# A state-space stack on eight cores: TensorE runs on a cleared tile ahead of the first load, chunk 0's normalisation root is taken apart from chunk 1's, and three operations of the first chunk go to VectorE

## The chip, the cores and the metric

The kernel runs on the eight cores of one Trainium2 chip. Every core computes a whole batch element through the first stages and a quarter of its tokens in the last ones, and no core talks to another. The metric is the time of the slowest core in microseconds. A profiled execution gives for each core the span from its first to its last instruction; the rows below are those of the slowest one, core 5.

## The reference, cut to what matters

```
def _L0_attn_a_ref(x, norm_w, W_in, conv_w, conv_b, W_x, W_dt, b_dt, A_log, D, W_out):
    for i in range(4):
        h = x * rsqrt(mean(x * x) + EPS) * norm_w[i]
        xi, z = split(h @ W_in[i].T)
        xc = silu(conv_b[i] + sum(pad(xi)[k:k + L] * conv_w[i][:, k] for k in range(4)))
        delta, Bm, Cm = split(xc @ W_x[i].T)
        delta = softplus(delta @ W_dt[i].T + b_dt[i])
        deltaA = exp(delta[..., None] * -exp(A_log[i]))
        BX = (delta * xc)[..., None] * Bm[:, :, None, :]
        _, hs = associative_scan(combine, (deltaA, BX), axis=1)
        y = einsum('bldn,bln->bld', hs, Cm) + D[i] * xc
        x = x + (y * silu(z)) @ W_out[i].T
    return x

x = x + _L0_attn_a_ref(_layernorm(x), ...)      # 2 x 1024 tokens of 128, inner width 256, 16 states
x = x + _L0_ffn_ref(_layernorm(x), ...)         # 8 experts, top 2
x = x + _L0_attn_b_ref(_layernorm(x), ...)      # linear attention
x = x + _L0_ffn_ref(_layernorm(x), ...)
```

The change touches only the state-space part `_L0_attn_a_ref`, and of it only what comes ahead of the first scan: the outer layernorm, the first layer's root-mean-square norm, its convolution, its softplus and the product u = delta * xc.

## The kernel before

Channels lie on the 128 partitions, tokens along the row. The 1024 tokens are two chunks of T = 512, so the four layers are eight chunk passes (kk = 0 to 7), each of 16 states. A state is one step: ScalarE writes exp(delta * A) to PSUM (`m_a_ps`), GpSimd (POOL) multiplies u by the broadcast row of B (`m_bx`), VectorE (DVE) runs the two halves of the scan (`m_h`) and for 11 of the 16 states the product with C (`m_pd`), GpSimd does the other 5 products (`m_pq`), and TensorE (PE) adds the products up in `m_y_ps` and spreads C over the partitions (`m_c_ps`). What each engine does in which step is written out by hand in `PE_ORDER`, `ACT_ORDER`, `DVE_ORDER` and `POOL_ORDER`; during the steps of a pass, the pieces named in them ("hn", "conv", "softplus" and so on) prepare the next one. Engines only meet through semaphores, and each takes its own instructions strictly in the written order.

For pass 0 there is nothing to hide the preparation under. It runs as a prologue:

- TensorE multiplies x by 1/128 (`ln_mean`, L208), VectorE centers (`ln_center`, L249), ScalarE squares, TensorE sums the squares of both chunks (`token_means`, L181) into eight columns of PSUM. VectorE adds epsilon (`root_input`, L195), GpSimd raises to the power -1/2 (`root_power`, L201), TensorE spreads the four roots of chunk 0 over the partitions (`spread_tokens`, L188) and VectorE scales: this is `m_hn` (L1288). `first_rms` folds the layer's own norm into the root of the layernorm; `ln_y` is the layernorm's root and is needed for the residual stream only.
- GpSimd multiplies the convolution taps into the input weights (`fold`, `m_weff`, L1414) when three loads of `s.wp` have landed. TensorE does the convolution: for each half of the 256 channels four taps, each a float32 matmul of 512 columns that shows as two records (L1056). ScalarE's tanh of a half (L1171) starts when its four taps are done.
- After the silu, the x and dt projections and the first half of the softplus, ScalarE has `m_ey` = exp(-|v|) and `m_up` = 1 + ey (it lies in the tile `m_sg`). Then `m_dd` = 1 - up on ScalarE ("kept", L1198), `m_dd` += ey on GpSimd ("lost", L1407), log on ScalarE, and on VectorE "floor" (L1303) and "delta" (L1308). GpSimd makes u (L1426) and begins the stream of `m_bx`. TensorE makes z (L1063), ScalarE its tanh (L1177), VectorE the gate (L1298).
- `rest_of_norm` on VectorE comes last before the first scan: two scalings of the residual stream (`ln_scale`, L268). TensorE's `prime` (L1094) waits for them, since `m_y_ps` lies in the banks `ln_ps` of the norm, and the first `m_c_ps` stands behind `prime` in TensorE's order.

## Time and profile before

| | us |
|---|---|
| median of 3 timed runs (lowest to highest) | 758.84 (758.73 to 759.98) |
| the profiled execution's own time | 766.12 |
| its span on the slowest core, core 5 | 763.2 |
| spans of cores 0 to 3 | 752.6, 752.4, 752.5, 752.3 |
| spans of cores 4 to 7 | 760.0, 763.2, 752.7, 746.7 |
| first scan begins, core 5 | 51.75 |
| busy on core 5: TensorE, VectorE, GpSimd, ScalarE | 646.6, 616.7, 572.9, 436.8 |

Time lies outside the span too: 766.12 against 763.2. A row of a timeline says when a group of instructions starts, how long it takes, its engine and line, output and inputs, how many, and in square brackets how long the engine sat idle before it and who released it. "issue" is time in which the engine waited for nothing that the profile shows.

### The profile page before, as it was taken

Reading aid. Unit: us, or ns where it says so; the run is one execution under the profiler, and the core shown is the slowest. Engines: PE = TensorE matmul, PEld = TensorE weight load, DVE = VectorE, ACT = ScalarE, POOL = GpSimd, SP = SyncE. Lnnn points to the kernel's source line nnn. Section 1 sums busy time; section 2 is a strip of 40 time slices with the busy share of each in tenths; the row PEclk is TensorE's granted clock in tenths of the full one; section 3 lists DMA queues with packets and bytes.
Section 4 is the critical chain, followed back from the end, with each engine's and each line's share of the span. In section 5 each row is a group of like instructions: output and inputs, shape, how many; then the busy total and the mean of one; then the engine's idle time right before and its main releaser. Section 6 shows DMA issues by size and latency. Waiting matters only on the chain. (4 is left out here: it accounts for less than half of the span.)

```text
span 763.2 us, 6658 instructions; the slowest of 8 cores (746.7 to 763.2 us)
## 1 busy us (share of the span) xinstructions
PE 646.6 (85%) x1950; PEld 341.1 (45%) x1950; DVE 616.7 (81%) x632; ACT 436.8 (57%) x698; POOL 572.9 (75%) x276
## 2 busy tenths in 40 slices
PE   4749998898897898998988998754995999989888
PEld 2313334333333333433433433321573777668677
DVE  1049999999999999899999999879638688657355
ACT  1354764674684594495485585342533777539276
POOL 3077999999999999799999899487244789712056
PEclk8957999999999998899999999869877999988579
DMA  5045446325236222426331642210000100000000
GB/s 161 13 119 106 81 80 182 75 80 139 71 82 195 69 86 73 141 78 162 95 87 42 164 95 96 71 55 27 27 1 27 56 28 0 2 29 2 0 1 7
DMA packets 30408, 55.48 MB, mean 73 GB/s; under 512 B 4748, under 2 KB 6156, under 8 KB 30372
## 3 DMA queue, kind: packets, MB, share of 16 engines
q1 hardware_dynamic: 29508, 53.80, 26.3%
q10 hardware_dynamic: 864, 1.26, 0.6%
q8 instruction: 15, 0.25, 0.1%
q14 instruction: 21, 0.17, 0.1%
HBM read 54.39 MB, written 0.66 MB: 72 GB/s over the span
## 5 line engine op out<-in xcount | busy, mean ns | idle before, releaser
L1431 POOL TENSOR_TENSOR m_bx<-m_u,m_bb 128x1024 f32<-128x1024 f32 x128 | 299.4, 2362 | 4.1 <-DMA m_bb<-rows 3.4
L1223 ACT ACTIVATE m_a_ps<-m_delta,m_aneg 128x512 f32<-128x512 f32 x256 | 172.2, 683 | 145.4 <-DVE m_h L1336 145.2
L1109 PE MATMUL m_y_ps<-m_pd,ident 128*128 128x512 f32 x352 | 178.5, 640 | 0.2 <-DVE m_pd L1347 0.2
L1336 DVE TENSOR_TENSOR_SCAN m_h<-m_a_ps,m_carry,m_bx 128x512 f32<-128x512 f32 x128 | 157.0, 1267 | 5.4 <-POOL m_bx L1431 4.7
L1336 DVE TENSOR_TENSOR_SCAN m_h<-m_a_ps,m_bx 128x512 f32<-128x512 f32 x128 | 149.2, 1207 | 0.9 <-DVE xn L268 0.2
L508 POOL TENSOR_TENSOR f_gl<-f_g,f_gh 128x1024 fp32r<-128x1024 f32 (+1 forms) x48 | 102.0, 2140 | 54.3 <-ACT f_gh L486 53.8
L1347 DVE TENSOR_TENSOR m_pd<-m_h,m_c_ps 128x1024 f32<-128x1024 f32 x88 | 107.3, 1220 | 10.1 <-issue 4.1
L1109 PEld LDWEIGHTS m_y_ps<-m_pd,ident 128*128 128x128 f32 x352 | 68.8, 204 | 83.4 <-issue 80.9
L1442 POOL TENSOR_TENSOR m_pq<-m_h,m_cc 128x1024 f32<-128x1024 f32 x40 | 94.3, 2357 | 13.5 <-DVE m_h L1336 13.1
L1109 PE MATMUL m_y_ps<-m_pq,ident 128*128 128x512 f32 x160 | 80.7, 628 | 7.5 <-POOL m_pq L1442 7.5
L1122 PE MATMUL m_c_ps<-m_bc,m_bc_sel 64*128 64x512 f32 x88 | 46.6, 530 | 41.8 <-DVE m_pd L1347 41.8
L481 ACT ACTIVATE f_g<-f_h_ps,f_bias 128x512 f32<-128x512 f32 (+1 forms) x96 | 54.1, 609 | 38.4 <-PE f_h_ps L389 38.2
L1122 PEld LDWEIGHTS m_c_ps<-m_bc,m_bc_sel 64*128 64x128 f32 x88 | 17.1, 195 | 109.4 <-DVE m_pd L1347 74.1
L1056 PE MATMUL banks<-m_hn,m_weff 128*128 128x512 f32 x128 | 61.3, 624 | 1.1 <-DVE m_hn L1288 0.8
L1109 PEld LDWEIGHTS m_y_ps<-m_pq,ident 128*128 128x128 f32 x160 | 30.9, 202 | 45.7 <-issue 37.7
L486 ACT ACTIVATE f_gh<-f_g 128x1024 fp32r<-128x1024 f32 (+1 forms) x48 | 44.1, 918 | 1.5
L1056 PEld LDWEIGHTS banks<-m_hn,m_weff 128*128 128x128 f32 x128 | 23.9, 196 | 29.9 <-issue 27.6
L387 PE MATMUL f_h_ps<-f_xh,f_wh 128*128 128x512 f32 (+1 forms) x96 | 36.3, 378 | 1.0 <-ACT f_g L481 0.5
L409 PE MATMUL f_y_ps<-f_gh,f_wl 128*128 128x512 f32 (+1 forms) x96 | 37.1, 398 | 0.0
L406 PE MATMUL f_y_ps<-f_gh,f_wh 128*128 128x512 f32 (+1 forms) x96 | 36.0, 384 | 1.1 <-DVE f_part L583 1.1
L389 PE MATMUL f_h_ps<-f_xh,f_wl 128*128 128x512 f32 (+1 forms) x96 | 35.1, 366 | 0.0
L388 PE MATMUL f_h_ps<-f_xl,f_wh 128*128 128x512 f32 (+1 forms) x96 | 35.1, 365 | 0.0
(194 smaller groups left out, 914.8 us busy)
## 6 DMA issues: line engine op xcount, KB each, us to landing
m_bb<-rows SPq DMA_DIRECT2D x128, 256.0 KB, 3.9
m_cc<-rows SPq DMA_DIRECT2D x40, 256.0 KB, 5.3
f_w<-in_ew SPq DMA_DIRECT2D x8, 512.0 KB, 3.2
...
```

The costliest lines, as they stand in the source:

```text
L409: pe.matmul(y_ps, f.wl[ex][:, rows[b]], gh[:, b, :], start=False, stop=False)
L481: act.activation(f.g[:, g % 2, b, 0:e.width], f.h_ps[b][:, 0:e.width], ACT.Gelu_apprx_tanh, bias=f.bias[:, ex * BIAS + b:ex * BIAS + b + 1 ...
L486: act.activation(f.gh[:, g % 2, b - 1:b + 1, 0:e.width], f.g[:, g % 2, b - 1:b + 1, 0:e.width], ACT.Copy).then_inc(s.gh, 1)
L508: pool.tensor_tensor(f.gl[:, g % 2, b, 0:e.width], f.g[:, g % 2, b, 0:e.width], f.gh[:, g % 2, b, 0:e.width].bitcast(F32), ALU.subtract).t ...
L1056: mm = pe.matmul(bank[h], m.weff[:, tap, h * P:(h + 1) * P], m.hn[:, c * T + tap:c * T + tap + T], start=(tap == 0), stop=(tap == TAPS - 1))
L1109: mm = pe.matmul(y_ps[:, h, :], k.ident[:], p[:, h, :], start=False, stop=(at == STATES), skip_group_check=True)
L1122: pe.matmul(c_ps[:, i % C_BANKS, :], m.bc_sel[:, STATES + n:STATES + n + 1].broadcast_to([BC_ROWS, P]), m.bc[:, kk % CHUNKS, :], start=Tru ...
L1223: act.activation(a_ps[:, i % A_BANKS, :], m.delta[:, kk % CHUNKS, h, :], ACT.Exp, scale=m.aneg[:, h * STATES + n:h * STATES + n + 1]).then ...
L1336: dve.tensor_tensor_scan(m.h[:, g % H_RING, h, :], a_ps[:, (HALVES * g + h) % A_BANKS, :], m.bx[:, g % BX_RING, h, :], 0.0 if first else m ...
L1347: dve.tensor_tensor(m.pd[:, i % PD_RING], m.h[:, g % H_RING], cb, ALU.mult).then_inc(s.pd, 1)
L1431: pool.tensor_tensor(m.bx[:, g % BX_RING], m.u[:, kk % CHUNKS], bb, ALU.mult).then_inc(s.bx, 1)
L1442: pool.tensor_tensor(m.pq[:, i % PP_RING], m.h[:, g % H_RING], cb, ALU.mult).then_inc(s.pp, 1)
```

## The change

TensorE runs three matmuls on a cleared tile (`rouse`): two before the first load is waited for, one after the variances. VectorE clears that tile first. The variances of the two chunks lie in different banks, so chunk 0's root input, power and spread wait for chunk 0 alone; the identity has its own semaphore, so the spread no longer waits for the other constants, and chunk 0's centering no longer waits for chunk 1's load. The fold of the weights goes from GpSimd to VectorE, for pass 0 alone, and so do "kept" (from ScalarE), "lost" and u (from GpSimd). `rest_of_norm` now stands right after the silu's second half on VectorE instead of right before the first scan. The load of `m_cw` is issued ahead of `m_wdt`.

```diff
@@ def norm_variances(ln, r, c):
+    if r == 0:
+        return ln.ps[c][:, 0:w]
@@ def mamba_loads(sp, m, s, d, layers):
+        sp.dma_start(m.cw[:], d.cw[j].broadcast_to([P, TAPS * INNER])).then_inc(s.wp, 16)
         sp.dma_start(m.wdt[:], d.wdt[j]).then_inc(s.wp, 16)
-        sp.dma_start(m.cw[:], d.cw[j].broadcast_to([P, TAPS * INNER])).then_inc(s.wp, 16)
@@ mamba_tensor, "spread"
-                pe.wait_ge(s.first, ROOT_STEPS)
+                pe.wait_ge(s.first, ROOT_STEPS * (c + 1))
@@ mamba_scalar, "kept"
+            if kk == 0:
+                return
@@ mamba_vector, "floor"
+            if kk == 0:
+                dve.wait_ge(s.up, 1)
+                dve.tensor_scalar(m.dd[:], m.up[:], -1.0, 1.0, ALU.mult, ALU.add).then_inc(s.kept, 1)
+                dve.wait_ge(s.kept, 1)
+                dve.tensor_tensor(m.dd[:], m.ey[:], m.dd[:], ALU.add).then_inc(s.lost, 1)
@@ mamba_vector, "delta"
+            if kk == 0:
+                dve.wait_ge(s.delta, 1)
+                dve.tensor_tensor(m.u[:, c], m.delta[:, c], m.xc[:, c], ALU.mult).then_inc(s.u, 1)
@@ mamba_vector, the prologue
-    rest_of_norm()
+            if item == ("hn",):
+                first_rms(dve, s, l, m, ln, 1)
+                first_roots(dve, l, ln)
+            if item == ("xc", 0):
+                rest_of_norm()
@@ mamba_pool
-    fold(0)
-    root_power(pool, s.first, 0, k, m.e_first[:], m.y_first[:], SEQ // P)
+    for c in range(CHUNKS):
+        blocks = slice(c * T // P, (c + 1) * T // P)
+        root_power(pool, s.first, c, k, m.e_first[:, blocks], m.y_first[:, blocks], T // P)
     ln_power(pool, l, k, ln, 0)
     low(0)
-    lost(0)
@@ the tensor block
+            def rouse(times):
+
+                for _ in range(times):
+                    pe.matmul(bank[0], m.sg[:, 0, 0:P], m.sg[:, 0, :], start=True, stop=True)
+
+            pe.wait_ge(io.warm, 1)
+            rouse(2)
             pe.wait_ge(io.norm, 16)
...
                 ln_variance(pe, l, k, ln, 0, c)
-            pe.wait_ge(io.consts, 16 * CONSTS)
+            rouse(1)
+            pe.wait_ge(io.ident, 16)
@@ the vector block
+            dve.memset(m.sg[:, 0, :], 0.0).then_inc(io.warm, 1)
...
             for c in range(CHUNKS):
                 dve.wait_ge(io.x[c], 16)
-            for c in range(CHUNKS):
                 ln_center(dve, l, ln, 0, c, x0, xn)
-            dve.wait_ge(io.consts, 16 * CONSTS)
-            first_rms(dve, s, l, m, ln)
-            ln_root(dve, l, ln, 0)
-            later_rms(dve, s, l, m, ln)
+            first_rms(dve, s, l, m, ln, 0)
+            first_fold(dve, s, m)
```

VectorE from the first centering to `m_hn`, before, with the semaphores that each instruction waits for:

```order
L249 TENSOR_TENSOR xn<-x,ln_ps 128x512 [waits l_mean,io_x1,io_x0]
L249 TENSOR_TENSOR xn<-x,ln_ps 128x512 [waits l_mean]
L195 TENSOR_SCALAR m_e_first<-ln_ps 128x8 [waits l_var,io_consts]
L195 TENSOR_SCALAR ln_e<-ln_ps 128x8 [waits l_var]
L1390 TENSOR_TENSOR m_t_first<-ln_e,ln_y 128x4 [waits l_newton]
L1393 TENSOR_TENSOR m_y_first<-m_y_first,m_t_first 128x4 [waits m_first,m_later]
L1288 SCALAR_TENSOR_TENSOR m_hn<-xn,m_wp,banks 128x512 [waits m_wp,m_rstd]
```

The same stretch in the changed kernel, whose own line numbers stand here:

```order
L251 TENSOR_TENSOR xn<-x,ln_ps 128x512 [waits l_mean,io_x0]
L251 TENSOR_TENSOR xn<-x,ln_ps 128x512 [waits l_mean,io_x1]
L197 TENSOR_SCALAR m_e_first<-ln_ps 128x4 [waits l_var]
L1411 TENSOR_TENSOR m_weff<-m_cw,m_wp 128x1024 [waits m_wp]
L1291 SCALAR_TENSOR_TENSOR m_hn<-xn,m_wp,banks 128x512 [waits m_wp,m_rstd]
L197 TENSOR_SCALAR m_e_first<-ln_ps 128x4 [waits l_var]
L1403 TENSOR_SCALAR ln_e<-ln_ps 128x4 x2
```

The root input takes four columns and no constants, the fold stands between it and `m_hn`, and all that concerns chunk 1 and `ln_y` has moved behind `m_hn`.

VectorE from the silu to the first scan, before:

```order
L1293 SCALAR_TENSOR_TENSOR m_xc<-banks,m_wp,m_sg 128x512 [waits m_sg] x2
L1303 SCALAR_TENSOR_TENSOR banks<-banks,m_dd 128x1024 [waits m_lost]
L1308 TENSOR_TENSOR m_delta<-banks,m_sg 128x1024 [waits m_s1,m_ll]
L1298 SCALAR_TENSOR_TENSOR m_z<-m_zth,banks 128x1024 [waits m_zth]
L268 TENSOR_TENSOR xn<-xn,ln_ps 128x512 [waits l_rstd,m_hn]
L268 TENSOR_TENSOR xn<-xn,ln_ps 128x512 [waits l_rstd]
L1336 SCALAR_TENSOR_TENSOR m_h<-m_a_ps,m_bx 128x512 [waits l_out,m_a,m_bx]
```

And now:

```order
L1296 SCALAR_TENSOR_TENSOR m_xc<-banks,m_wp,m_sg 128x512 [waits m_sg] x2
L1422 TENSOR_TENSOR m_t_first<-ln_e,ln_y 128x4 [waits l_newton,io_consts,m_hn]
L1425 TENSOR_TENSOR m_y_first<-m_y_first,m_t_first 128x4 [waits m_first,m_later]
L270 TENSOR_TENSOR xn<-xn,ln_ps 128x512 [waits l_rstd] x2
L1307 TENSOR_SCALAR m_dd<-m_sg 128x1024 [waits l_out,m_up]
L1309 TENSOR_TENSOR m_dd<-m_ey,m_dd 128x1024 [waits m_kept]
L1311 SCALAR_TENSOR_TENSOR banks<-banks,m_dd 128x1024 [waits m_lost]
L1316 TENSOR_TENSOR m_delta<-banks,m_sg 128x1024 [waits m_s1,m_ll]
L1319 TENSOR_TENSOR m_u<-m_delta,m_xc 128x1024 [waits m_delta]
L1301 SCALAR_TENSOR_TENSOR m_z<-m_zth,banks 128x1024 [waits m_zth]
L1347 SCALAR_TENSOR_TENSOR m_h<-m_a_ps,m_bx 128x512 [waits m_a,m_bx]
```

The scalings of the residual stream have gone from in front of the first scan to behind the silu, and three operations of 1024 columns have come to VectorE.

TensorE's first instructions in the changed kernel, up to the convolution; before, the three rows on `m_sg` were not there and the row on the identity waited for io_consts:

```order
L1700 MATMUL banks<-m_sg 128x512 [waits io_warm]
L1700 MATMUL banks<-m_sg 128x512
L210 MATMUL ln_ps<-x,mean_w 128x512 [waits io_x0,io_norm]
L210 MATMUL ln_ps<-x,mean_w 128x512 [waits io_x1]
L183 MATMUL ln_ps<-mean_w,ln_s 128x1 [waits l_sq]
L183 MATMUL ln_ps<-mean_w,ln_s 128x1 x3
L183 MATMUL ln_ps<-mean_w,ln_s 128x1 [waits l_sq]
L183 MATMUL ln_ps<-mean_w,ln_s 128x1 x3
L1700 MATMUL banks<-m_sg 128x512
L190 MATMUL banks<-ident,m_y_first 128x128 [waits m_first,io_ident]
L190 MATMUL banks<-ident,m_y_first 128x128 x3
```

The third of the added matmuls stands between the variance of chunk 1 and the spread of chunk 0, so the spread is behind both.

## Rows read from the trace of the kernel before

**Rows 1.** The page: first line.

```profile
span 763.2 us, 6658 instructions; the slowest of 8 cores (746.7 to 763.2 us)
```

**Rows 2.** Timeline of core 5, prologue up to the tanh.

```profile
9.35 0.96 PE L181 MATMUL ln_ps<-mean_w,ln_s 128*128 128x1 f32 x8
...
10.95 1.05 PE L181 MATMUL ln_ps<-mean_w,ln_s 128*128 128x1 f32 x8 [0.65 <-ACT ln_s L238]
11.11 2.34 POOL L1414 TENSOR_TENSOR m_weff<-m_cw,m_wp 128x1024 f32<-128x1024 f32 x1 [10.29 <-DMA m_cw<-in_cw]
...
12.89 0.17 DVE L195 TENSOR_SCALAR m_e_first<-ln_ps 128x8 f32<-128x8 f32 x1 [2.65 <-DMA mine<-in_mine]
...
13.42 1.64 POOL L201 TENSOR_TENSOR m_y_first<-m_e_first,minus_half 128x8 f32<-128x8 f32 x1
...
15.21 2.04 PE L188 MATMUL banks<-ident,m_y_first 128*128 128x128 f32 x8 [3.20 <-POOL m_y_first L201]
...
17.29 0.75 DVE L1288 SCALAR_TENSOR_TENSOR m_hn<-xn,m_wp,banks 128x512 f32<-128x512 f32 x1 [0.23 <-PE banks L188]
...
18.09 9.45 PE L1056 MATMUL banks<-m_hn,m_weff 128*128 128x512 f32 x16 [0.84 <-DVE m_hn L1288]
...
24.21 0.69 ACT L1171 ACTIVATE m_sg<-banks,m_hcb 128x512 f32<-128x512 f32 x1 [10.90 <-PE banks L1056]
...
27.64 0.69 ACT L1171 ACTIVATE m_sg<-banks,m_hcb 128x512 f32<-128x512 f32 x1 [2.08 <-PE banks L1056]
```

**Rows 3.** Windows, core 5: length; PE, PEld, DVE, ACT, POOL busy; clock, DMA.

```profile
18.00:24.00 6.00, 5.91 (x9) 2.61 (x10) 0.04 (x1) 0.00 (x0) 0.00 (x0) 0.60 0.00 0
...
120.00:420.00 300.00, 268.76 (x622) 110.95 (x622) 290.59 (x262) 185.90 (x299) 284.83 (x128) 0.95 0.36 102
```

**Rows 4.** Timeline of core 5, softplus to first product.

```profile
38.11 1.06 ACT L1198 ACTIVATE m_dd<-m_sg 128x1024 f32<-128x1024 f32 x1
...
40.48 1.06 ACT L1201 ACTIVATE m_sg<-m_sg 128x1024 f32<-128x1024 f32 x1
...
41.62 1.23 DVE L1303 SCALAR_TENSOR_TENSOR banks<-banks,m_dd 128x1024 f32<-128x1024 f32 x1 [11.85 <-POOL m_dd L1407]
42.95 1.23 DVE L1308 TENSOR_TENSOR m_delta<-banks,m_sg 128x1024 f32<-128x1024 f32 x1
...
44.23 3.78 PE L1063 MATMUL banks<-m_hn,m_wp 128*128 128x512 f32 x4 [9.39 <-DVE m_delta L1308]
44.26 2.34 POOL L1426 TENSOR_TENSOR m_u<-m_delta,m_xc 128x1024 f32<-128x1024 f32 x1 [2.67 <-DVE m_delta L1308]
...
48.05 1.02 ACT L1177 ACTIVATE m_zth<-banks 128x1024 f32<-128x1024 f32 x1 [5.22 <-PE banks L1063]
...
49.11 1.22 DVE L1298 SCALAR_TENSOR_TENSOR m_z<-m_zth,banks 128x1024 f32<-128x1024 f32 x1 [4.93 <-ACT m_zth L1177]
...
51.58 3.78 PE L1094 MATMUL m_y_ps<-m_xc,ident 128*128 128x512 f32 x4 [3.56 <-DVE xn L268]
51.75 2.34 DVE L1336 TENSOR_TENSOR_SCAN m_h<-m_a_ps,m_bx 128x512 f32<-128x512 f32 x2 [0.22 <-DVE xn L268]
...
56.20 1.22 DVE L1347 TENSOR_TENSOR m_pd<-m_h,m_c_ps 128x1024 f32<-128x1024 f32 x1 [2.11 <-PE m_c_ps L1122]
```

**Rows 5.** Timeline of core 5, first pass: where GpSimd and VectorE sat idle.

```profile
59.81 2.34 POOL L1442 TENSOR_TENSOR m_pq<-m_h,m_cc 128x1024 f32<-128x1024 f32 x1 [1.55 <-DVE m_h L1336]
...
69.81 1.22 DVE L1347 TENSOR_TENSOR m_pd<-m_h,m_c_ps 128x1024 f32<-128x1024 f32 x1 [0.77 <-DVE m_h L1336]
...
74.08 2.36 POOL L1442 TENSOR_TENSOR m_pq<-m_h,m_cc 128x1024 f32<-128x1024 f32 x1 [2.68 <-DVE m_h L1336]
```

**Rows 6.** Groups by line and form: count, busy us, mean ns, idle before.

```profile
L201 POOL TENSOR_TENSOR m_y<-m_e,minus_half 128x4 f32<-128x4 f32 x6 | 6.1, 1018 | 1.8 <-DVE m_e L195 1.7
L519 DVE CAST f_wh<-f_w 128x1024 fp32r<-128x1024 f32 x6 | 4.1, 683 | 0.0
```

**Rows 7.** One line on core 5: ns shortest, median, longest.

```profile
L525 DVE TENSOR_TENSOR f_wl<-f_w,f_wh x8: 1219/2270/10008, 520.9 to 642.0; 128x1024 fp32r<-128x1024 f32 x8
```

More of the change, by code:

```diff
@@ L87 @@
 EARLY_DVE = {2: "merge", 4: "center", 7: "root", 10: "scale", 12: "rest0", 14: "rest1"}
-CONSTS = 5
+CONSTS = 4
 EXPERTS = 8
@@ L1273, in mamba_scalar, with mamba_vector @@
                 early[EARLY_ACT[n]]()
-def mamba_vector(dve, m, s, k, x, banks, bank, y_ps, c_ps, a_ps, rest_of_norm, early):
+def mamba_vector(dve, m, s, l, k, ln, x, banks, bank, y_ps, c_ps, a_ps, rest_of_norm, early):
     def project(kk, piece, h=None):
@@ L1375, in mamba_vector, with first_rms, first_roots, fold_conv @@
     residual(LAST)
-def first_rms(dve, s, l, m, ln):
-    dve.wait_ge(l.var, CHUNKS)
-    root_input(dve, s.first, 0, m.e_first[:], ln.ps[0][:, 0:SEQ // P], 1.0 + EPS, EPS * EPS)
+def first_rms(dve, s, l, m, ln, c):
+    blocks = slice(c * T // P, (c + 1) * T // P)
+    dve.wait_ge(l.var, c + 1)
+    root_input(dve, s.first, c, m.e_first[:, blocks], norm_variances(ln, 0, c), 1.0 + EPS, EPS * EPS)
+def first_roots(dve, l, ln):
+    for c in range(CHUNKS):
+        i = dve.tensor_scalar(ln.e[:, c * T // P:(c + 1) * T // P], norm_variances(ln, 0, c), 1.0, EPS, ALU.mult, ALU.add)
+    i.then_inc(l.newton, 1)
+def fold_conv(eng, s, m, j):
+    eng.wait_ge(s.wp, 48 * j + 48)
+    w = m.wp[:, 0:INNER].rearrange("p (a i) -> p a i", a=1).broadcast_to([P, TAPS, INNER])
+    eng.tensor_tensor(m.weff[:], m.cw[:].rearrange("p (a i) -> p a i", a=TAPS), w, ALU.mult).then_inc(s.weff, 1)
+def first_fold(dve, s, m):
+    fold_conv(dve, s, m, 0)
 def later_rms(dve, s, l, m, ln):
@@ L1391, in later_rms @@
     dve.wait_ge(s.later, 1)
-    dve.wait_ge(s.first, ROOT_STEPS)
+    dve.wait_ge(s.first, ROOT_STEPS * CHUNKS)
     dve.tensor_tensor(m.y_first[:, later], m.y_first[:, later], m.t_first[:, later], ALU.mult).then_inc(s.later, 1)
@@ L1409, in fold @@
     def fold(j):
-        pool.wait_ge(s.wp, 48 * j + 48)
         wait(pool, s.z_ps, CHUNKS * j)
-        w = m.wp[:, 0:INNER].rearrange("p (a i) -> p a i", a=1).broadcast_to([P, TAPS, INNER])
-        pool.tensor_tensor(m.weff[:], m.cw[:].rearrange("p (a i) -> p a i", a=TAPS), w, ALU.mult).then_inc(s.weff, 1)
+        fold_conv(pool, s, m, j)
     def root(kk):
@@ L1424, in spread_u @@
             c = kk % CHUNKS
-            pool.wait_ge(s.delta, kk + 1)
-            pool.tensor_tensor(m.u[:, c], m.delta[:, c], m.xc[:, c], ALU.mult).then_inc(s.u, 1)
+            if kk:
+                pool.wait_ge(s.delta, kk + 1)
+                pool.tensor_tensor(m.u[:, c], m.delta[:, c], m.xc[:, c], ALU.mult).then_inc(s.u, 1)
             pool.wait_ge(s.u, kk + 1)
@@ L1442, in product @@
         pool.tensor_tensor(m.pq[:, i % PP_RING], m.h[:, g % H_RING], cb, ALU.mult).then_inc(s.pp, 1)
-    fold(0)
-    root_power(pool, s.first, 0, k, m.e_first[:], m.y_first[:], SEQ // P)
+    for c in range(CHUNKS):
+        blocks = slice(c * T // P, (c + 1) * T // P)
+        root_power(pool, s.first, c, k, m.e_first[:, blocks], m.y_first[:, blocks], T // P)
     ln_power(pool, l, k, ln, 0)
     low(0)
-    lost(0)
     for g in range(STEPS):
@@ L1518, in build @@
             sem("io_" + n) for n in ("norm", "consts", "stored", "merged", "ffn", "own", "half"))
+        io.ident, io.warm = sem("io_ident"), sem("io_warm")
         io.x = [sem(f"io_x{c}") for c in range(CHUNKS)]
@@ L1645, in _ @@
                 sp.dma_start(x0[:, c * T:(c + 1) * T], d.x[:, c * T:(c + 1) * T]).then_inc(io.x[c], 16)
-            sp.dma_start(k.ident[:], d.ident).then_inc(io.consts, 16)
+            sp.dma_start(k.ident[:], d.ident).then_inc(io.ident, 16)
             sp.dma_start(k.const[:], d.const).then_inc(io.consts, 16)
@@ L1733, in _ @@
                 dve.wait_ge(io.x[c], 16)
-            for c in range(CHUNKS):
                 ln_center(dve, l, ln, 0, c, x0, xn)
-            dve.wait_ge(io.consts, 16 * CONSTS)
-            first_rms(dve, s, l, m, ln)
-            ln_root(dve, l, ln, 0)
-            later_rms(dve, s, l, m, ln)
+            first_rms(dve, s, l, m, ln, 0)
+            first_fold(dve, s, m)
             def rest_of_norm():
                 dve.wait_ge(s.hn, 1)
+                dve.wait_ge(io.consts, 16 * CONSTS)
+                later_rms(dve, s, l, m, ln)
                 ln_scale(dve, l, ln, 0, xn)
@@ L1760, in _ @@
                      "rest1": lambda: weights_rest(dve, e1, f, 1)}
-            mamba_vector(dve, m, s, k, xn, banks, bank, y_ps, c_ps, a_ps, rest_of_norm, early)
+            mamba_vector(dve, m, s, l, k, ln, xn, banks, bank, y_ps, c_ps, a_ps, rest_of_norm, early)
             merge(1)
```

## The prediction

> **What bounds the kernel now.** I read the page first, then windows by stage, then the timeline of the first 75 us. The span is 763.2 us on the slowest core [rows 1]. In the scans VectorE is busy 290.59 of 300 us, GpSimd 284.83 and TensorE 268.76 [rows 3]: VectorE sets the pace, GpSimd is close behind. The prologue is another matter. There one chain runs from engine to engine, and whatever shortens it moves the whole scan stage. The reader should see two stretches of it.
>
> In the first, up to the tanh [rows 2], `m_e_first` waits 2.65 us, released by the last constant (`mine`); GpSimd, which has just ended the fold, takes 1.64 us for eight roots per partition; then spread (2.08 us to the start of `m_hn`), `m_hn`, and the convolution, whose first half takes 6.12 us (18.09 to 24.21) and whose second takes 3.43 (24.21 to 27.64). Same work, so the first half ran mostly at the lower clock: the window from 18 to 24 us grants 0.60 on the mean [rows 3], between the levels 0.5 (1.2 GHz) and 1.0 (2.4 GHz).
>
> In the second, from the softplus to the first product [rows 4], ScalarE makes `m_dd`, GpSimd adds to it, then floor, delta, z on TensorE, tanh, gate, two scalings, and only then `prime` (3.78 us) and the first `m_c_ps`. The first product starts at 56.20, though the first scan had started at 51.75: VectorE sat idle 2.11 us for TensorE.
>
> **The second stretch, step by step.** I keep 38.08, where `m_up` is ready (0.03 ahead of the row at 38.11), and count 0.06 us for each hand-over, as the rows have it.
> - "kept" on VectorE: one source, SBUF, float32, 1024 columns. No row shows this form; the nearest is the cast of the same size, 683 ns [rows 6]; the bound above is 1.23, as delta [rows 4]. I take 0.68: 38.14 to 38.82. ScalarE skips its 1.06; the log stood 1.31 behind its last instruction (39.17 to 40.48, a table load), so it now runs from 39.4 to 40.46 instead of to 41.54.
> - "lost" on VectorE: 1.22 in place of GpSimd's 2.34 (u has the same size [rows 4]): 38.88 to 40.10. Floor 40.15 to 41.38, delta 41.44 to 42.67. Before, delta started at 42.95: 1.5 us gained (0.95 at the upper bound of "kept").
> - u on VectorE, 42.73 to 43.95, so GpSimd's stream starts at 44.0 instead of 46.7 (44.26 and 2.34, and its hand-over): 2.7 us earlier.
> - z on TensorE from 42.72, 3.78 us: 46.50. Tanh 46.54 to 47.56, gate 47.60 to 48.82. The scalings are gone from here; their new place is an idle stretch, since VectorE waited 11.85 us ahead of floor [rows 4]. If that cover were gone they would cost 1.4. The first scan starts near 48.9 instead of 51.75: 2.9 us.
> - `prime` waits for the scalings no longer and follows z at 46.50, ends at 50.3, the first `m_c_ps` at about 51.1. The two first scans take 2.34, to 51.2. So the first product starts at 51.3 instead of 56.20: **4.9 us**.
> - VectorE's idle 0.77 us at 69.81 [rows 5] comes while TensorE works off a backlog at the lower clock. With z, `prime` and `m_c_ps` in one unbroken stretch of 8 us, where before it sat idle 3.56 us between z and `prime` [rows 4], the clock should be up before the first sums. I add 0.8.
>
> VectorE paces the scans, so its shift counts, if GpSimd can follow. GpSimd starts 2.7 earlier, and had 1.55 and 2.68 us idle in the first pass while it waited for a scan [rows 5]: together 6.9, above the 5.7 that it must follow. Second stretch: **5.7 us**; the bounds are 2.9 (only the first scan's shift holds) and 5.8 (the product right behind the scans).
>
> **The first stretch.** The two matmuls ahead of the load take 4 records, at the lower clock 0.86 each (`prime`, 3.78 for four, less the drain [rows 4]): from the cleared tile at about 1.3 to 4.9. The first mean matmul could start at 5.6, so they delay nothing on core 5; a core whose load lands before 4.9 loses the difference. Then chunk 0's variances end at 10.3 [rows 2], its root input follows at 10.4 and the power takes 1.02 instead of 1.64 [rows 6]: roots at 11.7. They can't be spread yet. Behind chunk 1's variances (end 12.0 [rows 2]) stands the third tile matmul, 0.86 to 1.7 us; spread starts between 12.9 and 13.8 instead of 15.21, and takes 1.1 to 2.08. Convolution starts between 14.9 and 16.7 instead of 18.09; I take 15.85 (tile matmul at the higher clock, spread at the lower): 2.2 us.
> The fold needs the same three loads, which landed at 11.11 [rows 2]; reordering two issues changes what lands last, not when all have. Fold 11.15 to 12.4, before `m_hn` at 15.0. Queued behind it is only `m_hn`. If the loads came at 13.8 or later it would hold the chain, though never longer than before, when GpSimd's 2.34 stood there.
> Chunk 1's and `ln_y`'s roots go behind `m_hn`: 1.02 and 1.64 on GpSimd, done by about 19, and TensorE wants them after the convolution, past 21.5.
> The convolution's first half: 3.6 at the higher clock all through, 6.9 at the lower (twice 3.43 [rows 2]). TensorE now has work at 12 to 13, 13 to 15 and from 15.85, where before it had 3.2 us of idle [rows 2]; so the clock should be up sooner, if not from the start. I take the middle, 5.2 instead of 6.12: 0.9 us. First stretch: **3.1 us**, bounds 0.5 (a lower clock everywhere, each variance and the tile matmul slow too) and 5.7 (14.9 + 3.65 against 24.21).
>
> **Sum.** 3.1 + 5.7 = 8.8 us. The profiled execution would go from 766.12 to 757.3. It is 7.3 above the median of the runs, and I take the difference over: 758.84 - 8.8 = **750.0 us**. Passes 1 to 7 and the later parts keep their instructions and take only the shift.
>
> **A rule that speaks against it.** In the scans, one VectorE product with both inputs in SBUF took 10.008 us on core 5 against 1.219 at its shortest [rows 7], while GpSimd ran one product after another; three of the eight cores show that. The change moves three such operations (fold, "lost", u) to VectorE. "Lost" and u meet an idle GpSimd: the one stood before its stream, the other is what the stream waits for. The fold can meet the power of 1.02 us, and costs at most that in either order; it has 2.6 us of slack. So it stays at nothing in the sum, and at 1.0 less gain in the bound.
> The Trainium skill, "SBUF — State Buffer", section on the two separate sides of SBUF, says that such a VectorE instruction and a GpSimd one that reads SBUF exclude each other for the whole instruction, whoever starts first. This trace's 10.008 agrees in kind; by that rule "kept", if it uses both ports, would be exposed as well, and it too meets an idle GpSimd.
>
> **The rivals.**
> 1. *The clock stays low through the convolution.* For: TensorE's short one-column matmuls did not keep the clock up before. Against: there is more work between. First stretch 0.5 to 1.3, sum near 6.6: 752.2 us.
> 2. *The clock stays high from the means on.* For: the tile matmuls and the means nearly touch. Against: one matmul is thin cover from 10 to 15 us, and every core must have it. Sum 11.4: 747.4.
> 3. *GpSimd becomes the bound of the first pass.* Its shift is 2.7, and the idle it gives back may be bound to the order of its products. Then second stretch 2.9, sum 6.0: 752.8.
> 4. *The late collision falls otherwise.* The product of [rows 7] stands in the last pass beside GpSimd's stream; held 10.0 instead of 1.2, it sets VectorE back 8.8. The change alters nothing there but shifts the clock phases, and the slowest core counts. If the usual slowest core gets this hit once more, the sum is nothing: 758.8; it ends slower than before once the prologue gives under 8.8, and with 6.6 gives 761.0. If it is freed of one: near 742.
> 5. *The change doesn't do what it says*: the delta starts no earlier since the log holds it. The log ends at 40.46, ahead of floor's end at 41.38; excluded within 0.9 us.
>
> **How the numbers follow.** Forecast as worked out, 748 to 751.5: 0.45. Rival 1: 0.20. Rival 2: 0.10. Rival 3: 0.13. Rival 4: 0.07 towards slower (0.04 of it slower than before by over 0.2%, 0.03 within), 0.05 towards faster. Rival 5 and what I don't see: none of weight. A measurement here can tell 0.2%, 1.5 us. So faster 0.93, same 0.03, slower 0.04. The range for 8 in 10 takes in rivals 1 to 3 and their bounds and cuts both halves of rival 4: 744.5 to 755.5.
>
> **What would show it.** Right: power of 128x4 at about 1.0 us starting near 10.6; `m_hn` near 15.0; tanh near 21; "kept" on VectorE at 0.7; delta at 1.5 us closer to `m_up`; z, `prime` and `m_c_ps` without a gap; first product 13.2 us after `m_up` instead of 18.1; no idle at the fourth product; VectorE's first product 8 us earlier on nearly every core. Wrong: idle on VectorE ahead of scans, released by `m_bx`; the convolution's first half at over 6.5 us; spread later than 13.8; the fold over 1.3 us; or a prologue shift of 8 us that is no longer there at the end of the scans.

## The result, and the profile after

The changed kernel takes 749.84 us (median of 4 runs, 747.61 to 753.54); the kernel before, run beside it, 759.19 us (4 runs, 758.73 to 759.98). The ratio is 0.9884 with a 95% interval of 0.9847 to 0.992, so the changed kernel is faster; the medians differ by 9.35 us, where 8.8 was forecast (750.0 us). In some of the executions below the cores of one die ran at a lower clock and took longer; the ratios leave these out, the medians don't. The profiled execution took 750.35 us, on its slowest core 6:

```profile
span 748.5 us, 6674 instructions; the slowest of 8 cores (735.6 to 748.5 us)
```

The spans [rows 1] now spread over 13 us instead of 16.5, and their mean went from 754.1 to 743.9. Since each core has its own clock phases, I read the same instruction on all eight timelines and took means (us):

| start of | before | after | shift |
|---|---|---|---|
| first power | 13.31 | 10.27 | 3.04 |
| spread | 15.11 | 13.11 | 2.00 |
| convolution | 17.99 | 15.75 | 2.24 |
| tanh (first `m_sg`) | 24.04 | 20.52 | 3.52 |
| `m_ey` | 35.76 | 32.24 | 3.52 |
| delta | 42.79 | 37.75 | 5.04 |
| first `m_bx` on GpSimd | 46.51 | 40.32 | 6.19 |
| first scan | 51.49 | 45.06 | 6.43 |
| first product `m_pd` | 55.94 | 47.44 | 8.50 |
| first `f_wl` of the last pass | 520.17 | 511.07 | 9.10 |

So the first stretch gave 3.5 (3.1 forecast), the second 8.50 - 3.52 = 5.0 at the first product (4.9 forecast). Now the rows that answer [rows 4]. The timeline of core 6 of the changed kernel, softplus to first product:

```profile
35.34 1.06 ACT L1193 ACTIVATE m_ey<-m_sg 128x1024 f32<-128x1024 f32 x1
...
37.51 0.69 DVE L1307 TENSOR_SCALAR m_dd<-m_sg 128x1024 f32<-128x1024 f32 x1 [6.88 <-ACT m_sg L1195]
38.24 1.23 DVE L1309 TENSOR_TENSOR m_dd<-m_ey,m_dd 128x1024 f32<-128x1024 f32 x1
...
39.50 1.23 DVE L1311 SCALAR_TENSOR_TENSOR banks<-banks,m_dd 128x1024 f32<-128x1024 f32 x1
...
40.84 1.23 DVE L1316 TENSOR_TENSOR m_delta<-banks,m_sg 128x1024 f32<-128x1024 f32 x1
42.10 1.23 DVE L1319 TENSOR_TENSOR m_u<-m_delta,m_xc 128x1024 f32<-128x1024 f32 x1
...
42.12 3.76 PE L1065 MATMUL banks<-m_hn,m_wp 128*128 128x512 f32 x4 [7.88 <-DVE m_delta L1316]
43.41 9.28 POOL L1462 TENSOR_TENSOR m_bx<-m_u,m_bb 128x1024 f32<-128x1024 f32 x4 [8.92 <-DVE m_u L1319]
...
45.70 1.90 PE L1096 MATMUL m_y_ps<-m_xc,ident 128*128 128x512 f32 x4
...
46.97 1.22 DVE L1301 SCALAR_TENSOR_TENSOR m_z<-m_zth,banks 128x1024 f32<-128x1024 f32 x1 [3.64 <-ACT m_zth L1179]
...
48.15 2.34 DVE L1347 TENSOR_TENSOR_SCAN m_h<-m_a_ps,m_bx 128x512 f32<-128x512 f32 x2
...
50.52 1.22 DVE L1358 TENSOR_TENSOR m_pd<-m_h,m_c_ps 128x1024 f32<-128x1024 f32 x1
```

Everything from the copy to u stands on VectorE, one behind the other; the gate is followed by the scans with nothing between; `prime` follows z at once, and the clock rises on the way (1.90 for four where it was 3.78). The product has no idle time ahead of it.

The first stretch is less tidy. The timeline of core 6, mean matmuls to tanh, answers [rows 2]:

```profile
8.03 1.97 PE L210 MATMUL ln_ps<-x,mean_w 128*128 128x512 f32 x2 [0.95 <-DMA x<-in_x]
...
11.54 0.16 DVE L197 TENSOR_SCALAR m_e_first<-ln_ps 128x4 f32<-128x4 f32 x1 [0.74 <-PE ln_ps L183]
11.62 1.22 DVE L1411 TENSOR_TENSOR m_weff<-m_cw,m_wp 128x1024 f32<-128x1024 f32 x1
11.85 1.86 POOL L203 TENSOR_TENSOR m_y_first<-m_e_first,minus_half 128x4 f32<-128x4 f32 x1 [11.03 <-DVE m_e_first L197]
...
13.24 2.05 PE L1700 MATMUL banks<-m_sg 128*128 128x512 f32 x2
...
15.09 1.91 PE L190 MATMUL banks<-ident,m_y_first 128*128 128x128 f32 x8
...
17.84 9.10 PE L1058 MATMUL banks<-m_hn,m_weff 128*128 128x512 f32 x16 [0.84 <-DVE m_hn L1291]
...
23.61 0.69 ACT L1173 ACTIVATE m_sg<-banks,m_hcb 128x512 f32<-128x512 f32 x1 [11.34 <-PE banks L1058]
```

This core gained next to nothing up to the tanh (its own was 23.95 before). Core 3 of the same execution:

```profile
9.24 1.02 POOL L203 TENSOR_TENSOR m_y_first<-m_e_first,minus_half 128x4 f32<-128x4 f32 x1 [8.42 <-DVE m_e_first L197]
...
10.20 1.10 PE L1700 MATMUL banks<-m_sg 128*128 128x512 f32 x2
...
10.68 1.23 DVE L1411 TENSOR_TENSOR m_weff<-m_cw,m_wp 128x1024 f32<-128x1024 f32 x1 [1.59 <-DMA m_wdt<-in_wdt]
...
11.14 1.05 PE L190 MATMUL banks<-ident,m_y_first 128*128 128x128 f32 x8
...
16.84 0.69 ACT L1173 ACTIVATE m_sg<-banks,m_hcb 128x512 f32<-128x512 f32 x1 [4.49 <-PE banks L1058]
```

The same matmuls take half the time: tile 1.10 against 2.05, spread 1.05 against 1.91. Before, the tanh stood between 23.33 and 24.94 on all cores; now between 16.84 and 23.61. The windows answer [rows 3]; first core 6, then core 3 (the clock is the third number from the end):

```profile
14.00:18.00 4.00, 3.16 (x11) 2.11 (x9) 0.96 (x4) 0.00 (x0) 0.06 (x1) 0.50 0.16 64
18.00:24.00 6.00, 6.00 (x10) 2.64 (x11) 0.00 (x0) 0.39 (x1) 2.56 (x2) 0.68 0.00 0
110.00:410.00 300.00, 270.80 (x618) 111.17 (x617) 291.19 (x262) 187.04 (x300) 287.37 (x130) 0.94 0.36 103
```

```profile
13.00:17.00 4.00, 3.97 (x9) 1.81 (x10) 0.19 (x3) 0.16 (x1) 2.62 (x2) 1.00 0.19 69
```

Core 3 never left the level of 2.4 GHz through the convolution (its first half took 3.8 us). Core 6 was at 1.2 GHz from 14 to 18 us and for most of the six us behind, where the mean is 0.68. The third row shows the scans as they were: VectorE busy 291.19 of 300 us.

Last, [rows 5] and [rows 7]. The idle time at the fourth product did not go (timeline and one window of core 6):

```profile
60.45 3.04 PE L1111 MATMUL m_y_ps<-m_pq,ident 128*128 128x512 f32 x4
...
63.43 0.50 PE L1124 MATMUL m_c_ps<-m_bc,m_bc_sel 64*128 64x512 f32 x1
...
64.02 1.22 DVE L1358 TENSOR_TENSOR m_pd<-m_h,m_c_ps 128x1024 f32<-128x1024 f32 x1 [0.66 <-DVE m_h L1347]
...
68.30 2.36 POOL L1473 TENSOR_TENSOR m_pq<-m_h,m_cc 128x1024 f32<-128x1024 f32 x1 [1.73 <-DVE m_h L1347]
```

```profile
60.00:62.00 2.00, 2.00 (x3) 0.66 (x2) 2.00 (x2) 0.69 (x2) 2.00 (x2) 0.50 0.36 126
```

The product at 64.02 starts when its row of C is there: the bracket names the scan, but that ended at 63.37, and the row at 63.93. The row stands behind four sums in TensorE's order, which took 3.04 us, from 60.45 on at the lower clock. And the late product was held on this core (line L527, shortest, median, longest ns):

```profile
L527 DVE TENSOR_TENSOR f_wl<-f_w,f_wh x8: 1218/2264/10000, 513.4 to 629.5; 128x1024 fp32r<-128x1024 f32 x8
```

### The profile page after: what moved, and what is told of

Same layout as the page of the kernel before. It is cut to its first block and busy times, and to the rows that moved or that the text cites. A ratio compares the mean times of both kernels' runs of the same rounds, so it can differ in the third digit from the quotient of the medians.

```text
span 748.5 us, 6674 instructions; the slowest of 8 cores (735.6 to 748.5 us)
## 1 busy us (share of the span) xinstructions
PE 642.8 (86%) x1956; PEld 337.8 (45%) x1956; DVE 620.6 (83%) x639; ACT 435.5 (58%) x697; POOL 567.3 (76%) x274
## 5 line engine op out<-in xcount | busy, mean ns | idle before, releaser
L1111 PE MATMUL m_y_ps<-m_pq,ident 128*128 128x512 f32 x160 | 83.2, 645 | 7.5 <-POOL m_pq L1473 7.5
L585 DVE SCALAR_TENSOR_TENSOR f_part<-f_y_ps,f_bias,f_wb 128x512 f32<-128x512 f32 (+1 forms) x24 | 15.9, 662 | 23.8 <-PE f_y_ps L415 14.1
```

Source lines behind the costliest of these rows:

```text
L1111: mm = pe.matmul(y_ps[:, h, :], k.ident[:], p[:, h, :], start=False, stop=(at == STATES), skip_group_check=True)
```

## The experiments

Each was run beside the kernel before, in three sessions; its median there was 765.72, 760.47 and 764.96 us over 15 to 19 executions. Kernels are compared by ratio and by the stages of their profiles, not by these medians. "The exp" is `m_ey`. Stage times are means over eight cores.

**1. No tile matmuls.**

```
             pe.wait_ge(io.warm, 1)
-            rouse(2)
...
-            rouse(1)
```

> The changed kernel without its three matmuls on the cleared tile. Theory (the prediction's): the tile matmuls buy the clock, the third also holds the spread back by 0.9 to 1.7 us. Without them the convolution starts near 15.2 us on the mean of the cores (changed kernel 15.75), its first half takes 6.0 us as before (changed kernel 4.8), the tanh starts near 21.2 instead of 20.5, and the kernel is 0.7 us slower than the changed one, 8.3 us faster than before. Rival (the tile matmuls are what the first stretch gained): tanh near 23.5, the kernel 3 us slower than the changed one.

Measured: 753.08 us, ratio 0.9896 (0.9792 to 1.0001). The convolution's first half took 6.04 us, as before the change (6.05), and the tanh came at 22.08. That is 1.56 later than in the changed kernel's first profile and 1.9 later than in the mean of its kind (20.16, below). Against expectation the loss begins ahead of the convolution: the power started at 11.33 instead of 10.27. The tile matmuls raise the clock for the mean and variance matmuls too, which I had left out: in the changed kernel it rose on all eight cores between 4.3 and 7.5 us, without them on one core before 19 us. With its input later, the power also met the fold on six cores and took 1.67 us instead of 1.23. So the tanh lies between the theory's 21.2 and the rival's 23.5.

**2. Without the third one only.**

```
                 ln_variance(pe, l, k, ln, 0, c)
-            rouse(1)
```

> The changed kernel with its first two tile matmuls but not the third. Theory: on a core whose clock is high at the variances the third costs 0.9 us and keeps the clock, on one whose clock is low it costs 1.7 and gives nothing. Convolution on the mean near 14.7 (changed kernel 15.75), first half near 5.6 us (4.8), tanh near 20.3 (20.5): no change within 0.5 us. Rival (without the third every core's clock is low in the convolution): first half 6.5 or more, tanh at 21.2 or later.

Measured: 750.17 us, ratio 0.9877 (0.9789 to 0.9966). Spread 12.17 instead of 13.11, convolution 14.76 instead of 15.75: one us won. Its first half took 5.86 instead of 4.77: the same us lost. Tanh 20.62 against 20.52. The third matmul is worth nothing on balance: it delays the chain by what it gives the clock.

**3. The scalings back behind the projection.**

```
-            if item == ("xc", 0):
-                rest_of_norm()
+    rest_of_norm()
     for kk in range(LAST + 1):
```

> The changed kernel with the scalings of the residual stream back in front of the first scan, nothing else. Theory: the gate ends, then 1.3 us of scaling, then prime (3.8 us at the lower clock) and the first C row: the first product starts 4.0 us later after the softplus than in the changed kernel (19.1 instead of 15.1 us behind the start of the second exponential), and the kernel is 4 to 5 us slower than the changed one. Rival (the second stretch is gained by the three operations on VectorE): only the 1.3 us of the scalings come back.

Measured: 761.67 us, ratio 0.9997 (0.9936 to 1.0058), the whole gain gone. The first product came 22.5 us after the exp: later than either theory, and later than before the change (20.2). The edit moves more than the scalings. In the changed kernel `rest_of_norm` also holds the two products of 128x4 of `later_rms`, which before the change stood ahead of `m_hn` (L1390, L1393), where they took 0.16 us each. They now stand in front of the first scan for the first time. The timeline of core 4:

```profile
36.81 11.56 POOL L1461 TENSOR_TENSOR m_bx<-m_u,m_bb 128x1024 f32<-128x1024 f32 x5 [8.91 <-DVE m_u L1319]
...
41.54 2.24 DVE L1421 TENSOR_TENSOR m_t_first<-ln_e,ln_y 128x4 f32<-128x4 f32 x1
43.81 2.27 DVE L1424 TENSOR_TENSOR m_y_first<-m_y_first,m_t_first 128x4 f32<-128x4 f32 x1
46.00 1.27 DVE L270 TENSOR_TENSOR xn<-xn,ln_ps 128x512 f32<-128x512 f32 x2
47.33 3.78 PE L1096 MATMUL m_y_ps<-m_xc,ident 128*128 128x512 f32 x4 [8.02 <-DVE xn L270]
```

With both inputs in SBUF, they take 2.24 and 2.27 us beside GpSimd's stream; in the changed kernel they stand at 29 us on core 6, where GpSimd is idle:

```profile
29.09 0.15 DVE L1422 TENSOR_TENSOR m_t_first<-ln_e,ln_y 128x4 f32<-128x4 f32 x1
...
29.27 0.16 DVE L1425 TENSOR_TENSOR m_y_first<-m_y_first,m_t_first 128x4 f32<-128x4 f32 x1
```

Each was held for about one GpSimd instruction (2.3 us), on six cores both and on two the second alone: 3.7 us on the mean. The scalings (1.27 for two, one input in PSUM) were not, and before the change they stood beside the same stream and took 1.27 as well. So an earlier stream does not make their old place dearer; the products that now go with them do. Less these 3.7 (an estimate), the first product would have come 18.8 us after the exp, near the theory's 19.1. The Trainium skill, "SBUF — State Buffer", section "SBUF: two separate sides", calls the pair of ports that the two engines share an exclusive lock, held for a whole instruction; by that rule each product waits for one `m_bx`, and the trace agrees.

**4. The fold back on GpSimd.**

```
-            first_fold(dve, s, m)
...
+    fold(0)
     for c in range(CHUNKS):
         blocks = slice(c * T // P, (c + 1) * T // P)
         root_power(pool, s.first, c, k, ...)
```

> The changed kernel with the fold of the weights back on GpSimd ahead of the power. The fold starts when the loads have landed, near 10.8, and ends near 13.2; the power follows in 1.0 to 14.2, spread and convolution from there. Theory (the fold's place matters for the power, not for itself): convolution near 17.0 on the mean instead of 15.75, tanh near 21.7 to 22.3 instead of 20.5; the kernel 1.2 to 1.8 us slower than the changed one. Rival (the fold is hidden anyway, the third tile matmul holds the spread): no change.

Measured: 759.25 us, ratio 0.9964 (0.9916 to 1.0013). Power 13.28, where it was before the change; convolution 17.45; tanh 23.19, 2.7 us later than the changed kernel and beyond the theory's 22.3. The convolution's first half also lost (5.74 against 4.77): here the later start found the clock lower. The kernel lost about 6 us by the ratios (0.9964 beside 0.9884), twice what the tanh tells. Cores 2 and 3 of this profile show a clock of 0.81 from 25 us on; where the rest went stays open.

**5. The three softplus operations back, scalings kept in their new place.**

```
-            if kk == 0:
-                dve.wait_ge(s.up, 1)
-                dve.tensor_scalar(m.dd[:], m.up[:], -1.0, 1.0, ALU.mult, ALU.add).then_inc(s.kept, 1)
-                dve.wait_ge(s.kept, 1)
-                dve.tensor_tensor(m.dd[:], m.ey[:], m.dd[:], ALU.add).then_inc(s.lost, 1)
...
-            if kk == 0:
-                dve.wait_ge(s.delta, 1)
-                dve.tensor_tensor(m.u[:, c], m.delta[:, c], m.xc[:, c], ALU.mult).then_inc(s.u, 1)
```

> The changed kernel with only the three operations of the softplus given back: m_dd's copy on ScalarE, its sum and u on GpSimd; the scalings stay behind the silu. In the changed kernel the first product starts 15.2 us after the exp of m_ey (mean of the cores), before 20.2. Theory (the three operations take their own share, about 1.5 us, of the chain): delta 1.4 to 1.6 us later against the exp, GpSimd's first m_bx 2.7 later, the first scan 1.4 to 2.7 later, the first product 16.7 to 17.9 after the exp; the kernel 1.5 to 2.7 us slower than the changed one (near 752). Rival (all of the second stretch came from moving the scalings, and m_bx's start does not matter): first product within 0.5 us of 15.2 after the exp and the kernel within 0.5 us of the changed one. Second rival (most came from these three): first product at 19 or later after the exp.

Measured: 750.42 us, ratio 0.9869 (0.9824 to 0.9914). Delta 7.03 us after the exp (after: 5.51), first `m_bx` 10.76 (8.08), first scan 14.32 (12.82), first product 16.70 (15.20): 1.5 us, the theory's lower end. On core 7:

```profile
33.59 2.34 POOL L1429 TENSOR_TENSOR m_dd<-m_ey,m_dd 128x1024 f32<-128x1024 f32 x1 [4.16 <-ACT m_dd L1199]
...
38.61 2.34 POOL L1446 TENSOR_TENSOR m_u<-m_delta,m_xc 128x1024 f32<-128x1024 f32 x1 [2.68 <-DVE m_delta L1309]
```

The sum and u take 2.34 each again, on the engine that takes twice as long. The kernel's own time does not tell 1.5 us here: in this profile its tanh stood at 19.63, 0.9 ahead of the changed kernel's (20.52), though the first stretch is the same. At the first `f_wl` it was 481.6 us after the exp, 2.2 later than the mean of six kernels with the changed second stretch (479.3; 478.8 to 480.0), so the loss was still there in the last pass.

**6. The kernel before, with only the scalings moved.**

```
                 project(0, *item)
-    rest_of_norm()
+            if item == ("xc", 0):
+                rest_of_norm()
```

> The kernel before with one edit: the rest of the norm (the two scalings and their transposes) stands behind the silu of chunk 0 on VectorE and not behind the whole projection. Theory: nothing changes up to the tanh (24.0 us on the mean of the cores, as before); delta starts 7.0 us after the exp of m_ey as before; scalings and their transposes no longer stand between gate and prime, so the first product starts 16.5 to 17.9 us after the exp in place of 20.2, a gain of 2.3 to 3.7, and the idle time at the fourth product goes, so 2.3 to 4.4 us off the kernel (near 755 where before has 759). Rival (the order of TensorE is what counts and it gains nothing, since m_bx is the last to come at 10.8 us after the exp): first product at 19.5 or later after the exp, the kernel within 1 us of before.

Measured: 755.86 us, ratio 0.994 (0.9907 to 0.9974). Tanh 23.80; delta 7.03 after the exp; first product 16.74 after it. This one move of existing code gives 20.18 - 16.74 = 3.4 of the second stretch's 5.0; the three operations, put on top of it, the other 1.5. The idle time at the fourth product, expected to go, was there on all eight cores (0.59 to 2.10).

**7. The late weights products out of GpSimd's stream.**

```
-... 10: "scale", 12: "rest0", 14: "rest1"}
+... 10: "scale", 15: "rests"}
...
-                     "rest0": lambda: weights_rest(dve, e1, f, 0),
-                     "rest1": lambda: weights_rest(dve, e1, f, 1)}
+                     "rests": lambda: (weights_rest(dve, e1, f, 0), weights_rest(dve, e1, f, 1))}
```

> The changed kernel with the two early weights products of the last pass (f_wl, both inputs in SBUF) moved from its steps 12 and 14 to the end of its step 15, where GpSimd's stream of products has run out. In the changed kernel one of them took 10.0 us on five of the eight cores and 1.2 to 1.9 on the others. Theory (a VectorE instruction with two SBUF inputs waits while GpSimd's products run one after another, and that hold sets VectorE, which is the bound, back by 8.8): none takes over 2.5 us on any core; the cores that were held end 6 to 8.8 us earlier, the others within 1 us of the changed kernel; the slowest core, and with it the kernel, 3 to 7 us faster than the changed one. Rival (the hold lies in slack, or GpSimd's last products are what the end of the pass waits for): the durations shrink but the later stages start within 1 us of where they did. Second rival (the collision moves to the next such operations): one of the later ones takes 2.4 us or more on cores where it took 0.2, and the gain is under 2 us.

Measured: 745.5 us, ratio 0.982 (0.9782 to 0.9858). The two moved products take 1.2 us each on every core; the longest `f_wl`, 3.3, stands in a later stage, as it did in the kernel before, so "none over 2.5" held only for the moved ones. Of the later `f_wt`, three cores had one at 2.45 instead of 0.2, where the changed kernel and the kernel before had two and five: the collision did not move on. From the first product to the merge behind the scans it took 484.2 us instead of 490.4 in the changed kernel's profile. Line L527 on core 6:

```profile
L527 DVE TENSOR_TENSOR f_wl<-f_w,f_wh x8: 1215/1226/3315, 521.3 to 615.7; 128x1024 fp32r<-128x1024 f32 x8
```

What the hold is can be read from the changed kernel. Core 6, held, and then core 1, not held:

```profile
511.81 6.95 POOL L1462 TENSOR_TENSOR m_bx<-m_u,m_bb 128x1024 f32<-128x1024 f32 x3
513.37 10.00 DVE L527 TENSOR_TENSOR f_wl<-f_w,f_wh 128x1024 fp32r<-128x1024 f32 x1
518.73 2.33 POOL L1473 TENSOR_TENSOR m_pq<-m_h,m_cc 128x1024 f32<-128x1024 f32 x1
521.03 1.25 POOL L496 TENSOR_TENSOR f_xl<-xn,f_xh 128x512 fp32r<-128x512 f32 x1
```

```profile
508.53 7.97 POOL L1462 TENSOR_TENSOR m_bx<-m_u,m_bb 128x1024 f32<-128x1024 f32 x3
510.10 1.87 DVE L527 TENSOR_TENSOR f_wl<-f_w,f_wh 128x1024 fp32r<-128x1024 f32 x1
```

On core 6 the product ends 1.1 us after GpSimd's last instruction (522.28), about its own length: it had waited not for one GpSimd instruction but until the stream ran out. On core 1 it got in between two, at 1.87, and the three `m_bx` paid 1.0 for it (7.97 instead of 6.95). What decides between the two was not tried.

This run also has two cores without idle time at the fourth product. Core 4:

```profile
55.36 1.88 PE L1111 MATMUL m_y_ps<-m_pq,ident 128*128 128x512 f32 x4
...
58.84 1.22 DVE L1358 TENSOR_TENSOR m_pd<-m_h,m_c_ps 128x1024 f32<-128x1024 f32 x1
```

```profile
52.00:59.00 7.00, 5.89 (x19) 2.99 (x20) 6.93 (x7) 2.95 (x8) 7.00 (x4) 1.00 0.44 109
```

The same four sums took 1.88 us at the higher clock, and the product had nothing to wait for.

**8. A fourth tile matmul, between the two means.**

```
                 ln_mean(pe, l, k, ln, 0, c, x0)
+                if c == 0:
+                    rouse(1)
```

> The changed kernel with one more matmul on the cleared tile, between the mean matmuls of the two chunks. The three tile matmuls were worth 1.6 us at the tanh, the third alone nothing. Theory (what counts is that TensorE has no long gap between the first tile matmul and the variances, so that the higher clock comes sooner and stays): more cores run the convolution's first half in under 5 us, tanh at 19 to 20.3 on the mean in place of 20.5. Rival (the gap lies elsewhere, and the added matmul only delays the second mean): second mean 0.5 to 1.7 us later where the load has landed already, tanh at 20.5 to 21.5. The time of the kernel within 1.5 us of the changed one in either case.

Measured: 749.88 us, ratio 0.9864 (0.9821 to 0.9908). Tanh 19.76, convolution's first half 4.55. Inconclusive: kernels with the changed kernel's own first stretch had the tanh at 20.52, 19.63 (experiment 5), 20.49 (7) and 19.98 (9), mean 20.16 (experiment 3, whose first stretch is the same too, had 19.87), and the first half between 4.3 and 5.2.

**9. The changed kernel again, for comparison.**

> The changed kernel once more, beside the two that follow on the same chip, so that they can be compared with it and not only with the kernel before. Expected 0.986 to 0.990 of the kernel before; tanh at 19.6 to 20.6 us on the mean of the cores, first product 15.2 us after the exp, and three to six of the eight cores with a 10.0 us weights product. Rival (the 10.0 us holds belong to certain cores): cores 2, 4, 5, 6 and 7 again.

Measured: 750.84 us, ratio 0.9863 (0.9814 to 0.9913). First product 15.18 after the exp. On three cores the product was held, and not on the same ones: 1, 4 and 6. The rival falls: no fixed set of cores is held.

**10. The roots of both chunks together.**

```
-                pe.wait_ge(s.first, ROOT_STEPS * (c + 1))
+                pe.wait_ge(s.first, ROOT_STEPS * CHUNKS - 1)
...
-            first_rms(dve, s, l, m, ln, 0)
+            for c in range(CHUNKS):
+                first_rms(dve, s, l, m, ln, c)
             first_fold(dve, s, m)
...
+    pool.wait_ge(s.first, CHUNKS)
+    pool.tensor_tensor(m.y_first[:], m.e_first[:], k.minus_half[:, 0:SEQ // P], ALU.pow).then_inc(s.first, 1)
```

> The changed kernel with the split of the roots undone: both chunks' root inputs stand behind both variances and ahead of the fold, one power of 128x8 on GpSimd makes all, and the spread waits for it. In the changed kernel chunk 0's power of 128x4 starts at 10.3 us on the mean, and the spread at 12.7 to 13.1, where the third tile matmul ends. Theory (the split gains the variances of chunk 1, about 1.7 us, and 0.6 of the power, but part of it is lost behind the third tile matmul): power at 12.0, 1.64 long where the fold does not stand beside it and up to 2.9 where it does; spread at 13.8 to 15, tanh 0.8 to 2.0 us later than the changed kernel in the same call, and so the kernel. Rival (the third tile matmul sets the spread in any case): spread and tanh within 0.4 us. Second rival (the roots are the whole first stretch): tanh over 2.5 us later.

Measured: 754.29 us, ratio 0.9904 (0.9863 to 0.9945), beside the changed kernel's 0.9863 in the same session, so 3.1 us slower. Power 12.15, spread 14.57, convolution 17.46 (15.20 in run 9), first half 6.09 (4.78), tanh 23.55 (19.98). The spread came 2.0 us later (12.59 in run 9) and took 0.3 longer itself; 1.3 more went in the convolution's clock. Together that is 3.6 at the tanh, past the theory's 2.0 and the second rival's 2.5. Two cores of it show an order effect. Core 0, then core 2:

```profile
11.38 1.22 DVE L1410 TENSOR_TENSOR m_weff<-m_cw,m_wp 128x1024 f32<-128x1024 f32 x1
11.62 2.49 POOL L1475 TENSOR_TENSOR m_y_first<-m_e_first,minus_half 128x8 f32<-128x8 f32 x1 [10.79 <-DVE m_e_first L197]
```

```profile
11.09 1.65 POOL L1475 TENSOR_TENSOR m_y_first<-m_e_first,minus_half 128x8 f32<-128x8 f32 x1 [10.26 <-DVE m_e_first L197]
11.52 1.23 DVE L1410 TENSOR_TENSOR m_weff<-m_cw,m_wp 128x1024 f32<-128x1024 f32 x1 [0.58 <-DMA m_wdt<-in_wdt]
```

Where the fold starts first, the power is 0.84 longer; where the power starts first, neither is.

**11. What they point to, in one kernel.** The edit of experiment 7, and the tile matmul behind the variances put between the means (8 without the third).

> What the experiments point to, in one kernel: the changed kernel with both early weights products at the end of step 15 of the last pass, and the tile matmul that stood behind the variances put between the two means. Theory: the roots are spread as soon as they are there (spread at 12.0 to 12.4, tanh 19.2 to 20.5), no weights product over 2.5 us; 3 to 6 us faster than the changed kernel in the same call, 0.979 to 0.984 of the kernel before, and 0 to 1 us faster than the one with the late weights products alone. Rival (the order of clocks later in the kernel decides, and the gain is gone by the end): within 2 us of the changed kernel.

Measured: 743.82 us, ratio 0.9762 (0.9699 to 0.9826), against 0.9863 for the changed kernel in the same session: 7 us faster than it, one more than the theory's upper end. Convolution at 14.27, tanh 19.79, first product to merge 484.5 us. Nearly all of this is the late products; beside run 9 the tanh gained 0.2, within the scatter.

## Why the prediction was right, and where it wasn't

- *Second stretch up to the first product, 4.9 us:* right term by term. The copy 0.69 (0.68 taken, from [rows 6]), the sum and u 1.23, delta 1.52 us closer to the exp (1.5), first `m_bx` 2.67 earlier (2.7), first scan 2.91 (2.9), first product 4.98 (4.9). Experiments 5 and 6 split it as 3.4 for the scalings and 1.5 for the three operations on top of them. The working says that three operations with two SBUF inputs were moved, and left out the two small ones of `later_rms`, which move with the scalings; experiment 3 shows that it was their new place, where GpSimd is idle, that kept them free.
- *"I add 0.8" for the idle time at the fourth product:* wrong. It is still there on every core (0.64 to 2.02 us; first to fourth product 14.09 us on the mean, 13.69 before). The step that failed is that the clock, once up, would stay up. It was up at the first sums on seven of eight cores, as argued, but 0.1 us before to 2.9 us after the first product it fell to 1.2 GHz on every core. How long it stayed there goes with the idle time. Eight profiles have this second stretch (the changed kernel and experiments 1, 2 and 7 to 11; 4 is left out for its clock of 0.81), 64 cores in all. On ten of them the clock was back for good 5.5 to 5.7 us after the first product, and the idle time was 0.03 to 0.04 us. On 25 it fell once more, until 12.0 to 12.3, and the idle time was 0.64 to 0.66. On 29 it was back only at 12.5 to 13.5, and the idle time was 1.54 to 2.02. So the cause that the prediction named, a backlog of TensorE at the lower clock, is borne out, and what it forecast of the clock was wrong. No experiment set the clock by itself; the grouping and the wait for the row of C are what shows it. By the last pass the shift was 0.6 larger than at the first product, but those of them with the last pass unchanged scatter there by 1.2 us (478.8 to 480.0 after the exp), so nothing can be booked to this term.
- *GpSimd can follow:* right. It kept 1.73 us (1.55 and 2.68 in [rows 5]) of idle time in the first pass on core 6, and no scan of that stretch waited for `m_bx` on any core. Rival 3 falls.
- *First stretch, 3.1 us:* the size is right on the mean (3.52 in the first profile, 3.9 by the mean of four), and so is the convolution's start, 2.24 earlier (2.2 taken). The step that failed is that one number was given for all cores, between 12.9 and 13.8 for the spread. Cores 2 and 6, with the clock down from about 8 us on, spread at 15.1, and core 3 at 11.14. Core by core rivals 1 and 2 both happened, and both went past their bounds: the gain at the tanh ran from about 0 (core 2: 23.33 to 23.38) to 8.1 us (core 3). The convolution's first half, 5.2 forecast, took 4.77 on the mean.
- *The fold costs nothing:* nearly. It met the power on two cores and cost the power 0.84, within the 1.0 allowed. That the tile matmuls "delay nothing" was said for core 5 and held there (first mean at 6.26). On four cores the first mean started at 5.01, right behind them, where five cores of experiment 1 started it at 4.04 to 4.47; the working had named this loss and given it no price. The third delays the spread and gives back only as much.
- *The terms of the first stretch are not independent.* Taking away the tile matmuls, the fold's move or the split costs 1.9, 3.0 and 3.4 us at the tanh (against 20.16), 8.3 together, where all of them gave 3.9. Each alone puts the convolution back to 5.7 to 6.1 us for its first half.
- *Rival 4, the late collision:* its mechanism is real and its chance was set too low for what it moves. Five cores were held instead of three, which gave back part of the gain: 9.10 us at the first `f_wl`, 7.2 at the merge behind the scans (545.0 to 537.9). In ten of the eleven profiles with a held core the slowest core is a held one. That the result still agrees with the forecast to 0.55 us is partly luck: from the merge to the end the mean of the cores took 206.0 us instead of 209.0, in stages that the change does not touch. The other kernels lie between 205 and 209 there; the cause wasn't tried.
